# First batch of a cross-attention kernel: rows loaded in halves, context by tiles, norm on four columns at once

## The edit

For the first batch, x is loaded in two halves of 256 rows, one from each queue, ahead of the other loads, and the context in four loads of a tile each, each with its own semaphore. The statistics of two row tiles need only their half. The inverse square root works on 128x4 operands, each instruction waiting for the one before it (11, and one for the epsilon), in place of single columns interleaved; the `NMR1` values are not made for this batch. In the list the whole norm stands ahead of the context's tiles, and the turned rows stand between tiles 1 and 2 of the context.

```diff
+N_FIRST1 = 8 + 1 + 11
...
-    first = [("first_loads",), ("ones",), *chain("ln1", 8, 0), ("wt_hi",), *[("ctx", 0, k) for k in range(4)],
-             *chain("ln1", N_LN1, 0)[8:], ("wt_lo",), ("turn_x", 0, 0), ("hi_x", 0, 0), ("turn_x", 0, 1), ("hi_x", 0, 1),
-             ("lo_x", 0, 0), ("lo_x", 0, 1), ("ws_hi", 0), ("q", 0), ("ws_lo", 0), ("out_q", 0), ("hi_q", 0),
+    first = [("first_loads",), ("ones",), *chain("ln1", N_FIRST1 + 4, 0), ("wt_hi",), ("wt_lo",), ("ctx", 0, 0), ("ctx", 0, 1),
+             ("turn_x", 0, 0), ("hi_x", 0, 0), ("turn_x", 0, 1), ("hi_x", 0, 1), ("lo_x", 0, 0), ("lo_x", 0, 1), ("ctx", 0, 2),
+             ("ctx", 0, 3), ("ws_hi", 0), ("q", 0), ("ws_lo", 0), ("out_q", 0), ("hi_q", 0),
...
+        def load_first(e, half):
+
+            e.dma_start(X1[:, 2 * half:2 * half + 2, :], x[256 * half:256 * half + 256, :].rearrange("(t p) d -> p t d", p=128)
+                        ).then_inc(sem(f"ld_first{half}"), 16)
...
                 if kind == "first_loads":
-                    load_x(engine, 0)
+                    load_first(engine, 0)
...
                 if kind == "first_loads":
+                    load_first(engine, 1)
                     engine.dma_start(wt_raw, WtT.rearrange("(k p) o -> p k o", p=128)).then_inc(sem("ld_wt"), 16)
-                    load_ctx(engine, 0)
+                    for k in range(4):
+                        engine.dma_start(CR[:, k, :], ctxT[128 * k:128 * k + 128, 0:S]).then_inc(sem(f"ld_ctx{k}"), 16)
...
-                    act.wait_ge(sem("ld_ctx"), 16 * (b + 1))
-                    if b > 0:
+                    if b == 0:
+                        act.wait_ge(sem(f"ld_ctx{k}"), 16)
+                    else:
+                        act.wait_ge(sem("ld_ctx"), 16 * b)
...
+                    elif b == 0 and i == 8:
+                        dve.wait_ge(done, 8)
+                        engine.tensor_scalar(VE1[:, :], MV1[:, :, 1], LN_EPS, None, ALU.add).then_inc(done, 1)
+                    elif b == 0 and i < N_FIRST1:
+                        rsqrt(dve, done, i, "1", VE1[:, :], RS1[:, :], i - 9)
+                    elif b == 0:
+                        q = i - N_FIRST1
+                        dve.wait_ge(done, N_FIRST1)
+                        engine.tensor_scalar(XN[:, q, :], xs[:, q, :], MV1[:, q, 0:1], RS1[:, q:q + 1], ALU.subtract,
+                                             ALU.mult).then_inc(sem("xn"), 1)
```

More of the change, by code:

```diff
@@ L456, in x_loaded @@
         def x_loaded(b):
-            return sem(f"ld_x{b % 4}"), 16 * (b // 4 + 1)
+            return sem(f"ld_x{b % 4}"), 16 * (b // 4 + (b % 4 > 0))
         def mask_loaded(b):
@@ L818, in scalar_program @@
                     q = i - N_SMALL1
-                    act.wait_ge(sem("ln1"), N_SMALL1 * (b + 1))
+                    act.wait_ge(sem("ln1"), N_FIRST1 + N_SMALL1 * b)
                     act.wait_ge(sem("x_t"), 2 * b)
@@ L1024, in vector_program @@
                     _, b, i = step
-                    at, done = N_SMALL1 * b, sem("ln1")
+                    at, done = N_FIRST1 + N_SMALL1 * (b - 1) if b > 0 else 0, sem("ln1")
                     xs = X1[:, 4 * b:4 * b + 4, :]
                     if i < 4:
-                        if i == 0:
+                        if b == 0 and i % 2 == 0:
+                            dve.wait_ge(sem(f"ld_first{i // 2}"), 16)
+                        elif b > 0 and i == 0:
                             dve.wait_ge(*x_loaded(b))
@@ L1040, in vector_program @@
                     elif i < N_SMALL1 - 4:
-                        if b > 0:
-                            dve.wait_ge(sem("xn"), 4 * b)
+                        dve.wait_ge(sem("xn"), 4 * b)
                         rsqrt_columns(dve, done, at + 16, "1", VE1, W1, RS1, i - 16)
@@ L1048, in vector_program @@
                             done, 1)
[L1049 to L1053, removed]
                 elif kind == "wt_lo":
```

## The computation

```python
x = x + xattn(ctx, layernorm(x), mask, mask, W_src, b_src, W_tgt, b_tgt, W_out, b_out)
x = x + ffn(layernorm(x), gate_w, w_gate, w_up, w_down, sw_gate, sw_up, sw_down)

def xattn(src, tgt, src_mask, tgt_mask, ...):
    k, v = split((src @ W_src.T + b_src) * src_mask)      # src 512 x 512, k and v 512 x 256
    q = (tgt @ W_tgt.T + b_tgt) * tgt_mask                # 8 heads of 32
    attn = softmax(q @ k.T / sqrt(32), masked)
    return concat([tgt, attn @ v]) @ W_out.T + b_out

def layernorm(x, eps=1e-05):
    m, v = mean(x), var(x)                                # over the 256 values of a row
    return (x - m) / sqrt(v + eps)
```

## Baseline

| | before |
|---|---|
| median of 3 runs | 1098.14 us (1098.1 to 1098.49) |
| the profiled execution | 1096.98 us |
| its span, first to last instruction | 1095.2 us |
| mean granted TensorE clock | 0.975 |
| PE, DVE, ACT, POOL busy | 94%, 63%, 41%, 33% of the span |
| PE busy, 0 to 16.6 us | 0.00 us |
| PE busy, 20 to 27 us | 6.96 us |
| PE busy, 43.4 to 60 us | 13.81 us of 16.60 |
| PE busy, 100 to 200 us | 99.04 us |

### One profiled run, no edit

The page is one execution under the profiler, slowest core; times in us unless marked ns, Lnnn a source line. Parts: engine busy times, 40 slices in busy tenths (PEclk is TensorE's granted clock), DMA queues, the critical chain, the costliest instruction groups (busy, mean ns, idle before and its releaser), DMA issues.

```text
span 1095.2 us, 14990 instructions
## 1 busy us (share of the span) xinstructions
PE 1031.6 (94%) x5238; PEld 789.6 (72%) x5238; DVE 691.9 (63%) x1627; ACT 452.4 (41%) x833; POOL 357.6 (33%) x199
## 2 busy tenths in 40 slices
PE   3779999999999996699899999999999999999997
PEld 2656777667766663377788888788888888888885
DVE  6867777777786568568456465465565565565453
ACT  2446566656567554434332323233322322332322
POOL 2368797979788774523200000000000000000000
PEclk9999999999999998799899999999999999999999
DMA  6443433434242232124122121121120120220320
GB/s 211 116 131 74 127 99 89 128 74 132 67 117 71 64 86 60 57 80 132 47 88 77 49 78 58 50 77 49 60 84 32 69 86 22 84 81 26 99 61 19
DMA packets 65610, 87.87 MB, mean 80 GB/s; under 512 B 10656, under 2 KB 31024, under 8 KB 65536
## 3 DMA queue, kind: packets, MB, share of 16 engines
q1 hardware_dynamic: 63936, 85.09, 26.8%
q10 hardware_dynamic: 1600, 1.84, 0.5%
HBM read 56.97 MB, written 4.46 MB: 56 GB/s over the span
## 4 chain that ended last, share of the span: by engine, by line
PE 85%; DVE 7%; ACT 3%; issue 1%; SPq 1%; POOL 1%; DMA 1%; DVEq 0%; ACTq 0%; POOLq 0%
PE ps L610 49%; PE pst L610 17%; PE ps L689 5%; PE ps L716 5%; PE pst L705 5%; PE ps L616 4%; PE ps L723 1%; DVE mx L1115 1%; ACT e_buf L809 1%; DVE qb L1249 1%; POOL e_sums L1303 1%; SPq L561 1%; DVE qb L1244 1%; SPq L496 1%; DVE weights L1163 1%
## 5 line engine op out<-in xcount | busy, mean ns | idle before, releaser
L610 PE MATMUL ps<-x_h,weights 128*128 128x512 f32 x1088 | 367.8, 399 | 0.8 <-DVE x L1108 0.8
L610 PEld LDWEIGHTS ps<-x_h,weights 128*128 128x128 f32 x1088 | 206.8, 190 | 51.0 <-DVE x L1108 1.0
L1115 DVE TENSOR_REDUCE mx<-ps 128x1 f32<-128x512 f32 x256 | 173.6, 685 | 90.9 <-PE ps L689 89.5
L610 PE MATMUL ps<-x_l,weights 128*128 128x512 f32 x544 | 216.0, 397 | 0.0
L809 ACT ACTIVATE hh<-qb 128x512 fp32r<-128x512 f32 x136 | 86.0, 633 | 302.6 <-DVE qb L1249 290.4
L610 PE MATMUL pst<-hh,weights 128*128 128x512 f32 x544 | 197.0, 404 | 0.0
L1244 DVE TENSOR_TENSOR qb<-ps,sg 128x512 f32<-128x512 f32 x136 | 94.0, 691 | 154.9 <-PE ps L610 150.5
L809 ACT ACTIVATE e_buf<-pst 128x512 f32<-128x512 f32 x256 | 149.1, 598 | 90.4 <-PE pst L705 88.5
L1303 POOL TENSOR_TENSOR e_sums<-e_sums,e_buf 128x1024 f32<-128x1024 f32 x64 | 154.3, 2411 | 11.3 <-ACT e_buf L809 4.6
L1251 DVE TENSOR_TENSOR hl<-qb,hh 128x512 fp32r<-128x512 f32 x136 | 94.3, 693 | 95.0 <-ACT hh L809 95.0
L809 ACT ACTIVATE sg<-ps 128x512 f32<-128x512 f32 x136 | 81.1, 596 | 108.5 <-PE ps L610 108.5
(11 more groups left out here) (147 smaller groups left out, 1376.9 us busy)
## 6 DMA issues: line engine op xcount, KB each, us to landing
cb<-combine_scratch SPq DMA_DIRECT2D x128, 256.0 KB, 3.2
q_stack<-q_h SPq DMA_DIRECT2D x128, 64.0 KB, 2.0
k_stack<-k_h SPq DMA_DIRECT2D x124, 64.0 KB, 2.0
ctx_raw<-in_ctxT SPq DMA_DIRECT2D x7, 1024.0 KB, 5.5
x<-in_x SPq DMA_DIRECT2D x8, 512.0 KB, 6.6
q_stack<-q_l SPq DMA_DIRECT2D x64, 64.0 KB, 2.0
out_x<-ob SPq DMA_DIRECT2D x16, 256.0 KB, 2.2
k_stack<-k_l SPq DMA_DIRECT2D x62, 64.0 KB, 2.0
```

The lines of the kernel that those rows point to most:

```text
L610: ins = engine.matmul(dst, lhsT, rhs, start=start and n == 0, stop=stop and n == len(terms) - 1)
L1115: engine.tensor_reduce(MX[:, g % 2, h // 2, h % 2, q:q + 1], bank(step), AX.X, ALU.max).then_inc(sem("max"), 1)
```

## Forecast, written ahead of the run

The prediction took the chain of waits ahead of TensorE's first projections as the bound; savings of 1.0, 3.1 and 1.2 us, together 5.3 us, passed to the end less some tenths, giving 1093.0 us, range 1091.0 to 1096.5.

## Measured

The kernel needs nearly the same time, 0.3% less.

The kernel after takes 1095.38 us (median of 10 executions, 1093.0 to 1096.67) against 1098.34 us for the kernel before on the same chips (10 executions, 1096.87 to 1099.72): ratio 0.997, 95% interval 0.9961 to 0.998, 3.0 us faster. One execution of either kernel varies by about 3 us or more, as much as the change is worth, so single traces are compared by stages and not by their ends.

What follows compares the result with a forecast made beforehand.

Steps and rivals of the forecast that it cites:

- The rows would land 1.0 us earlier: Load of x at the kernel's start: in halves on two queues, the second half lands 1.0 us earlier than now.
- The small arithmetic of the norm: First batch's norm, 7.57 to 12.64 us: 12 dependent four-column instructions replace 48 one-column ones, 2.0 us for 5.1, saving 3.1 us.
- Its price for the new form: In the norm's small arithmetic: a dependent eight-column instruction has a median of 165 ns, so 12 four-column ones take 2.0 us.
- The normalising: First batch's four tiles, 3.88 us beside GpSimd: with half running free of GpSimd, 2.7 us, so 1.2 us saved.
- The start of q: First projections on TensorE: transposes and the step after them stay 3.4 us, so q starts near 14.8 us, from 20.04.
- The context would keep up: Context ahead of the projections: tiles 0 and 1 ready by about 11 us, 2 and 3 about 17.2 us, when q ends.
- the shift should pass on to the end, less some tenths for changed alignment with the stacking DMAs: From the projections to the kernel's end: the 5.3 us saved ahead of them arrives at the end, less some tenths.
- almost without a stop: TensorE from the start of the projections at 20.04 us: it works on nearly without idling, 12.92 us of projections in one piece.
- a low clock as its way to a slower kernel: TensorE meeting later buffers: a longer reduced-clock stretch eats the 5 us and 3 more, 1101 us; chance of slower 0.05.

## Afterwards

### Why the prediction was right in its direction and range, and what missed

The forecast was 1093.0 us, within 1091.0 to 1096.5, about 5 us below the kernel before; 1095.38 us lies inside, nearer to the slow end. The main cause of the measured 3.0 us is the earlier start of the first projections (q), 5.6 us earlier in one pair of traces and 4.5 us in another; the main cause that it is not five is TensorE's granted clock. Behind the first projections TensorE stops for about 3 us, waiting for the bias columns from VectorE. In both traces of the kernel after, the clock fell to half (1.2 GHz) at that stop for 6.8 us in all, and the stage from the bias matmuls to the stacking (the moment SyncE begins to copy the second head group's q and k rows) took 13.7 and 13.9 us. In the kernel before that stage took 11.0 us in one trace, where the clock did not fall, and 12.5 us in another, where it fell for 3.4 us. With the stop filled by 12 matmuls without use, the kernel after kept the clock, the stage took 11.0 us, and the time went from 1095.38 to 1093.49 us.

The average of two traces of each kernel: the start won 5.1 us (20.0 against 15.0 us); 0.5 us went between q and the bias matmuls; 2.1 us went to the clock (13.8 against 11.7 us). That leaves 2.5 us at the stacking; the medians say 3.0 us. The difference is within what executions vary by.

The prediction was a sum of three savings ahead of q. The rows would land 1.0 us earlier: 1.5 us were measured (load 4.99 to 3.51 us). The small arithmetic of the norm would save 3.1 us: it saved 2.7. The prediction counted 48 one-column instructions there, where the profile has 44; the measured 5.1 us for them holds all the same. Its price for the new form was the duration of a dependent instruction, 165 ns; from start to start such a one takes 0.20 us, as its successor begins only after it and the handing over (6.33, 6.53, 6.74 us in the timeline). The normalising would save 1.2 us of 3.88: it saved 1.5 in one trace and 0.5 in the other, where it took 3.39 us. The start of q was forecast near 14.8 us, and came at 14.4 and 15.5. That part was right in its mechanism. Its sizes were so in the main, and part of their errors cancelled: 0.5 us more for the rows against 0.4 us less for the arithmetic, and 0.3 us more or 0.7 us less for the normalising.

The context would keep up: it did, tiles 2 and 3 had their low parts at 17.17 us, forecast for 17.2. Tiles 0 and 1 had theirs at 12.6 us, not 11, ahead of their use at 17.1. Not foreseen was VectorE, through which the 0.5 us between q and the bias matmuls went. Its first two low parts of the source weights took 2.52 us beside GpSimd in place of 1.28, and the v projections, which wait for the second pair of them, began 7.2 and 7.3 us after q in place of 7.1 and 7.0. The other half lies behind them: VectorE needed 7.19 us in place of 6.97 from taking up the second q projection to the bias columns, and TensorE's stop was 3.03 and 3.04 us in place of 2.83. With the short arithmetic undone alone it was 2.83 us again; why it is longer with it isn't shown.

The step that failed is "the shift should pass on to the end, less some tenths for changed alignment with the stacking DMAs". It rested on TensorE working "almost without a stop" behind the start of q. The stop of 2.83 us was in the trace of the kernel before, with the clock at 1.00 through it, and has no term in the prediction. The prediction did name a low clock as its way to a slower kernel, at no particular place and at 8 us, more than the whole gain; it belonged into the sum at about 2 us. With the stop filled in both kernels, the start is 5.4 us earlier, the stacking 4.9 us, the last context load 4.7 us, and the medians differ by 3.7 us (1097.2 and 1093.49 us): nearer to the forecast, and still not all of it. In that pair of traces 0.3 us more go between the last context load and the first store of the result (4.4 us apart). That stretch took 260.7 to 262.6 us over eight traces, and 262.3 and 260.7 us in two executions of the same kernel after; what moves it, and what the rest of the medians' difference is, stays open.

One more fall of the clock cost next to nothing: after the stacking began in the first trace of the kernel after, the clock was at half again from 50 to 55 us (0.79 from 43.4 to 60 us), but there SyncE's queue sets the pace, one DMA issue of 0.59 us after the other. TensorE's next long stop ended 18.4 us after the stacking began, 18.0 us in the first trace of the kernel before, where the clock was 1.00, and 18.2 us with the stop filled; in the first traces of both kernels the last context load came 260.1 us after the stacking began. In these traces a low clock cost time only where TensorE was what others waited for.

How much the single parts bring is told apart less well. With the norm's short arithmetic undone alone the kernel took 1095.35 us, no more than with it, though q began 2.3 us later than in one trace with it and 1.2 us later than in the other. Its trace had the shorter fall, 3.4 us, and the stacking began 0.85 us later than in the one and 0.5 us earlier than in the other. So the 2.7 us that this part saved ahead of q did not show in the median. With the context's tiles and order undone alone it took 1096.78 us, 1.4 us more, with overlapping intervals. The load of the rows in halves was never undone alone. Whether the earlier start makes the longer fall likelier, or two traces of each kernel met it so by chance, isn't shown: there are eight traces, and the fall differed between two executions of the same kernel before. The second traces came from a later session and another chip than the filled and undone kernels, which no run sets apart either.

The Trainium skill, page "TensorE: Matmul & The Clock Gate", section "What's actually happening", says that the array's clock is at 1.2 GHz when idle and is let up to 2.4 GHz by activity, and that the point at which it rises at a kernel's start varies from run to run of the same kernel. The traces agree, and show the same of the fall: one stop of 2.83 us in the kernel before left the clock at 1.00 in one execution and took it to half for 3.4 us in the other.

### What to carry to other kernels

Work won at the head of a kernel arrives at its end only if TensorE's later stops cost no more than they did. Here a stop of about 3 us on the path cost nothing, 1.5 us or 2.7 to 2.9 us beyond itself in lowered clock, and which of them changed between executions; 12 matmuls without use in the stop won 1.9 us back in the one kernel and 1.2 us in the other. So price each such stop in the stretch behind the change even where the one trace at hand shows the clock at 1.00, and look at the mean clock of all executions beside that of the traced one. To see what a low clock costs, compare stage lengths between two fixed events, not busy shares, and ask whether TensorE or a queue sets the pace there.

### What the runs showed of the hardware

A norm of four 128x256 tiles on VectorE took 1.38 us with GpSimd idle, 2.40 and 3.39 us in two executions of one kernel with GpSimd's subtractions beside it, and 3.88 us wholly beside them. VectorE's subtraction of 128x512 with both inputs in SBUF went from 0.64 us (1.28 for two) to 1.76 us beside the same operation on GpSimd. The Trainium skill, page "SBUF — State Buffer", section "Who interferes with whom", says that the two engines share a port pair, that contention for it is an exclusive lock, and that the order of issue decides who is blocked. The traces agree. In one execution the last tile of the norm was under way when GpSimd began its second subtraction late, at 10.62 us, and GpSimd took 2.01 us, while neither that tile (0.40 us) nor VectorE's own subtraction behind it (0.68 us) took longer than alone:

```profile
10.62 2.01 POOL L1291 TENSOR_TENSOR ctx_l<-ctx_raw,ctx_h 128x512 fp32r<-128x512 f32 x1 [0.51 <-ACT ctx_h L815]
```

In the other GpSimd began at 10.26 us, ahead of that tile at 10.35 us; GpSimd took 1.29 us, and the tile 1.35 us in place of 0.40:

```profile
10.26 1.29 POOL L1291 TENSOR_TENSOR ctx_l<-ctx_raw,ctx_h 128x512 fp32r<-128x512 f32 x1 [0.30 <-ACT ctx_h L815]
```

So about 1 us of the start is decided anew each time.

The granted clock of these rows does not tell TensorE's pace at the very start. It reads 1.00 from 20 to 27 us in the kernel before, yet the 128x512 matmuls begin 0.43 us apart up to 25.75 us and 0.23 us apart from 26.17 us on. In the kernel after the change from one to the other comes at 18 us.

Half of x on either queue, ahead of all other loads, landed 3.5 and 3.6 us after issue, where the whole had taken 5.0 us on one queue beside the target weights and the context. Whether the halves or the place made the difference is not told apart, as no run has one without the other. The loading of the context in one piece or in four made none: with it in one piece again the statistics began at 4.33 us, and at 4.27 and 4.40 us in the kernel after.
